# Symmetric attention scores taken from transposed blocks, and the work of a batch entry placed anew

## The diff under test

A batch entry's score matrix is symmetric, and so is its leaky form. The first four score tiles now stay in `score` (five buffers instead of two) and the mask, the sum and the exponential go to a tile `masked` of two buffers. A later tile computes only the 128-column blocks that no kept tile holds; the others are written into the PSUM tile by a TensorE transpose of the kept tile's block. Of the 64 blocks of an entry, 42 are computed and 22 transposed. With `KEPT` = 4, the matmuls of a slot are of 512 and 512 columns in slot 0, 384 and 512, 256 and 512, 256 and 384, and from slot 4 on 256 and 256.

The first period gets a loop of its own, in which the exponential of a tile is issued after the next tile's leaky pass. In later periods the attention is issued in four pieces (18 and 14 steps for the second half, 16 and 16 for the first) instead of six, the projection of the half 0 moves from slot 1 to slot 2, and it waits for one aggregated half instead of two. The rings of loaded adj tiles have three slots each (four, and two of double size, before). At the beginning `W_a` is loaded ahead of x and the first adj loads wait for x; at the end the last aggregation and projection are interleaved, the last normalisation is split between ScalarE and VectorE, and the last store between two queues. The output of `norm_squares` that nobody reads goes to `xp_t` in float32 instead of a bfloat16 tile.

```diff
-    NAT = 4
-    QUAD = 2
+    NAT = 3
+    QUAD = 3
+    KEPT = 4
...
+    def block_of(t):
+        return first_row(t) // P
+    def blocks(flat):
+        return flat.rearrange("p (b c) -> p b c", c=P)
...
             uses["u"].extend((("xT", k, 1), ("xp", k, 1)))
+        if k < B:
+            uses["u"].append(("xpT", k, 1))
         if j > 1:
             uses["u"].append(("w", j - 2, 0))
             uses["e"].append(("w", j - 2, 1))
         if k < B:
-            uses["u"].append(("xpT", k, 1))
             uses["e"].extend((("xsT", k, 0), ("xsT", k, 1)))
         if j > 0:
-            uses["u"].extend((("n", j - 1, 0), ("n", j - 1, 1)))
+            uses["u"].append(("n", j - 1, 0))
+            uses["u" if k < B else "e"].append(("n", j - 1, 1))
...
-        score = sb("score", [P, 2, N])
-        maskadd = sb("maskadd", [P, 2, N])
+        score = sb("score", [P, KEPT + 1, N])
+        masked = sb("masked", [P, 2, N])
...
+            def load_quad(m):
...
+                j, c = m // T, m % T
+                first = c % HT * QN + c // HT * P
                 for q in (0, 2, 1, 3):
-                    sp.dma_start(adj_quad[q * S:(q + 1) * S, n % QUAD].rearrange("r u b k -> r (u b) k"),
-                                 adj[j, c * QN:(c + 1) * QN, q * QN:(q + 1) * QN]
-                                 .rearrange("(b r) k -> r b k", r=S)).then_inc(quad_in[n % QUAD], 16)
+                    sp.dma_start(adj_quad[q * S:(q + 1) * S, m % QUAD],
+                                 adj[j, first:first + P, q * QN:(q + 1) * QN]
+                                 .rearrange("(b r) k -> r b k", r=S)).then_inc(quad_in[m % QUAD], 16)
...
             load_x(sp, 0, (0, 2))
+            sp.wait_ge(x_in[0], Q * 16)
             load_nat(0)
...
             def scores(j, i):
                 if i == 0:
+                    pe.wait_ge(xs_hi_ready, (j + 1) * 2)
+                if j + i > 0:
+                    pe.wait_ge(leaky_ready, j * T + i)
+                own = blocks(hi_lo(xs_hi, j))[:, block_of(i)], blocks(hi_lo(xs_lo, j))[:, block_of(i)]
+                hi, lo = blocks(hi_lo(xs_hi, j)), blocks(hi_lo(xs_lo, j))
+                done = [block_of(t) for t in range(min(i, KEPT))]
+                spans = {0: (slice(0, 4), slice(4, 8)), 1: (slice(1, 4), slice(4, 8)), 2: (slice(1, 4, 2), slice(4, 8)),
+                         3: (slice(1, 4, 2), slice(5, 8))}.get(i, (slice(1, 4, 2), slice(5, 8, 2)))
+                to = blocks(s_ps[:])
+                for cols in spans:
+                    pe.matmul(to[:, cols], own[0], hi[:, cols], start=True, stop=False)
+                if i == 0:
                     taken(("xsT", j, 0))
                     taken(("xsT", j, 1))
-                if j + i > 0:
-                    pe.wait_ge(leaky_ready, j * T + i)
-                rows_i = slice(first_row(i), first_row(i) + P)
-                hi, lo = xs_hi[:, j % 2], xs_lo[:, j % 2]
-                for hf in range(2):
-                    cols = slice(hf * HN, (hf + 1) * HN)
-                    pe.matmul(s_ps[:, cols], hi[:, rows_i], hi[:, cols], start=True, stop=False)
-                    pe.matmul(s_ps[:, cols], hi[:, rows_i], lo[:, cols], start=False, stop=False)
-                    mm = pe.matmul(s_ps[:, cols], lo[:, rows_i], hi[:, cols], start=False, stop=True)
+                for cols in spans:
+                    pe.matmul(to[:, cols], own[0], lo[:, cols], start=False, stop=False)
+                    mm = pe.matmul(to[:, cols], own[1], hi[:, cols], start=False, stop=True)
+                for t, col in enumerate(done):
+                    mm = pe.transpose(to[:, col], score[:, t, block_of(i) * P:(block_of(i) + 1) * P], ident[:])
                 mm.then_inc(score_full, 1)
...
                 dst, full = open_bank(("w", j, half))
                 taken(("n", j, half))
-                if j < B - 1:
-                    taken(("n", j, 1 - half))
...
                 for i in range(T):
                     scores(j, i)
                     if i == 0:
                         if nxt:
                             prep_xT(j + 1, 0)
                             prep_xT(j + 1, 1)
-                        if old:
-                            attend(j - 1, 1, 0, 12)
+                        attend(j - 1, 1, 0, 18)
                         if nxt:
                             prep_xp(j + 1, 0)
                     if i == 1:
                         if nxt:
                             prep_xp(j + 1, 1)
-                        if old:
-                            attend(j - 1, 1, 12, 18)
+                        attend(j - 1, 1, 18, C)
                         if nxt:
                             prep_gram(j + 1)
+                    if i == 2:
+                        if nxt:
+                            prep_xpT(j + 1, 0)
+                            prep_xpT(j + 1, 1)
                         if last:
                             project(j - 2, 0)
-                    if i == 2:
-                        if old:
-                            attend(j - 1, 1, 18, C)
-                        if nxt:
-                            prep_xpT(j + 1, 0)
-                            prep_xpT(j + 1, 1)
+                            if not nxt:
+                                project(j - 2, 1)
                     if i == 3:
                         if nxt:
                             prep_y(j + 1, 0)
-                        if old:
-                            aggregate(j - 1, 0, 0, HT)
+                        aggregate(j - 1, 0, 0, HT)
                     if i == 4:
                         if nxt:
                             prep_y(j + 1, 1)
-                        if old:
-                            attend(j, 0, 0, 12)
-                        if last:
+                        else:
+                            aggregate(j - 1, 1, 0, HT)
+                        attend(j, 0, 0, 16)
+                        if last and nxt:
                             project(j - 2, 1)
                     if i == 5:
-                        if old:
-                            attend(j, 0, 12, 26)
-                        else:
-                            attend(j, 0, 0, 12)
+                        attend(j, 0, 16, C)
                         if nxt:
                             prep_xsT(j + 1, 0)
                     if i == 6:
-                        if old:
-                            aggregate(j - 1, 0, HT, T)
-                            attend(j, 0, 26, C)
-                        else:
-                            attend(j, 0, 12, 22)
+                        aggregate(j - 1, 0, HT, T)
                         if nxt:
                             prep_xsT(j + 1, 1)
                     if i == 7:
-                        if old:
-                            aggregate(j - 1, 1, 0, T)
-                        else:
-                            attend(j, 0, 22, C)
+                        aggregate(j - 1, 1, 0 if nxt else HT, T)
             attend(B - 1, 1, 0, C)
             for half in range(2):
                 project(B - 2, half)
             for half in range(2):
                 aggregate(B - 1, half, 0, HT)
-            for half in range(2):
-                aggregate(B - 1, half, HT, T)
-            for half in range(2):
-                project(B - 1, half)
+            aggregate(B - 1, 0, HT, T)
+            aggregate(B - 1, 1, HT, HT + 2)
+            project(B - 1, 0)
+            aggregate(B - 1, 1, HT + 2, T)
+            project(B - 1, 1)
...
             def leaky(j, i):
                 act.wait_ge(score_full, j * T + i + 1)
-                if j * T + i >= 2:
-                    act.wait_ge(pt_ready, j * T + i - 1)
-                nc.scalar.activation(score[:, i % 2], s_ps[:], ACT.Prelu, alpha=SLOPE).then_inc(leaky_ready, 1)
+                if i > KEPT or j > 0:
+                    act.wait_ge(negv_ready, j * T + i if i > KEPT else (j - 1) * T + (i + 1 if i < KEPT else T))
+                nc.scalar.activation(score[:, kept(i)], s_ps[:], ACT.Prelu, alpha=SLOPE).then_inc(leaky_ready, 1)
             def exp_of_scores(j, i):
                 act.wait_ge(negv_ready, j * T + i + 1)
-                nc.scalar.activation(score[:, i % 2], score[:, i % 2], ACT.Exp, scale=-1.0,
+                nc.scalar.activation(masked[:, i % 2], masked[:, i % 2], ACT.Exp, scale=-1.0,
                                      bias=neg_max[:, j % 2, i:i + 1]).then_inc(exp_ready, 1)
...
+            act.dma_start(wa_sb[:], w_a).then_inc(wa_in, 16)
             load_x(act, 0, (1, 3))
-            act.dma_start(wa_sb[:], w_a).then_inc(wa_in, 16)
...
+            for i in range(T):
+                if i == 7:
+                    high_xsT(1, 0)
+                leaky(0, i)
+                if i > 0:
+                    exp_of_scores(0, i - 1)
...
-                    dve.wait_ge(negv_ready, k - 1)
-                nc.vector.tensor_scalar(maskadd[:, i % 2], adj_nat[:, k % NAT], 0.0, MASKED, ALU.is_le, ALU.mult
```

(152 more changed lines are left out.)

47 lines of the change are left out of this document (15 added, 32 removed).

## The program it belongs to

```python
Xp = x @ W_a
A = Xp @ Xp.T                      # symmetric, 1024 x 1024
mag = norm(A, axis=2)
A = A / (mag * mag.T)              # still symmetric
e = where(A >= 0, A, -0.2 * A)
att = softmax(where(adj > 0, e, MASK_VAL), axis=2)
x = layernorm(x + elu(att @ x + bias0))
x = layernorm(x + adj @ (x @ weight) + bias1)
```

## Where the time went without the edit

| what | value |
|---|---|
| time, median of 3 | 465.65 us |
| the profiled execution: time, span | 467.07 us, 465.3 us |
| TensorE matmul busy | 426.6 us, 92% |
| TensorE weight load busy (overlaps the matmuls) | 327.6 us, 70% |
| VectorE busy | 375.3 us, 81% |
| ScalarE busy | 255.9 us, 55% |
| GpSimd busy | 99.8 us, 21% |
| data moved by DMA | 89.20 MB, mean 192 GB/s |
| mean granted TensorE clock | 0.97 of full speed |

### Its profile

One profiled execution on the slowest core, in us unless ns is written; L12 is line 12 of the kernel. 1 busy time (PEld: TensorE's weight loads), 2 busy tenths in 40 slices (PEclk: granted clock), 3 DMA queues, 4 the chain that ended last, 5 costly groups with the idle time before them and its releaser, 6 DMA issues.

```text
span 465.3 us, 13211 instructions
## 1 busy us (share of the span) xinstructions
PE 426.6 (92%) x5456; PEld 327.6 (70%) x5456; DVE 375.3 (81%) x855; ACT 255.9 (55%) x418; POOL 99.8 (21%) x161
## 2 busy tenths in 40 slices
PE   6688779989998999999998999999998999699991
PEld 6676669765977669775977669775987767475841
DVE  0447788988889988999889988999789979968823
ACT  2255756573654765466664755476664755336252
POOL 0100001140102501135103501125103511015162
PEclk9788999999999999999999999999999999889996
DMA  9988318997699969996799979998499765934011
GB/s 232 239 228 206 115 48 186 238 244 197 173 251 239 243 152 226 218 247 205 212 246 234 226 178 236 232 230 242 116 229 246 194 184 168 274 105 121 20 45 45
DMA packets 88955, 89.20 MB, mean 192 GB/s; under 512 B 6464, under 2 KB 80704, under 8 KB 88896
## 3 DMA queue, kind: packets, MB, share of 16 engines
q1 hardware_dynamic: 88208, 88.04, 78.9%
q10 hardware_dynamic: 688, 0.33, 0.3%
HBM read 84.15 MB, written 4.19 MB: 190 GB/s over the span
## 4 chain that ended last, share of the span: by engine, by line
PE 63%; DVE 21%; issue 6%; ACT 6%; DMA 2%; POOL 1%; ACTq 0%; DVEq 0%; POOLq 0%
PE h_ps L363 17%; PE bank_u L377 17%; PE s_ps L341 5%; PE s_ps L343 5%; DVE score L717 4%; PE s_ps L342 4%; DVE p_t L727 4%; ACT score L526 3%; PE bank_e L299 3%; DVE adj_t L739 2%; DVE square L750 2%; PE bank_e L326 2%; PE bank_e L290 2%; DMA wa_sb<-in_L_gnn_W_a_dram 2%; PE bank_e L397 2%
## 5 line engine op out<-in xcount | busy, mean ns | idle before, releaser
L717 DVE CUSTOM_DVE_ANT_0 score<-score,maskadd 128x1024 f32<-128x1024 f32 x64 | 78.2, 1223 | 50.8 <-ACT score L526 50.8
L530 ACT ACTIVATE score<-score,neg_max 128x1024 f32<-128x1024 f32 x64 | 73.5, 1149 | 75.2 <-DVE neg_max L717 75.2
L377 PE MATMUL bank_u<-adj_t,x 128*128 128x512 f32 x240 | 106.8, 592 | 0.2 <-DVE z L801 0.2
L526 ACT ACTIVATE score<-s_ps 128x1024 f32<-128x1024 f32 x64 | 65.4, 1022 | 65.6 <-PE s_ps L343 64.3
L363 PEld LDWEIGHTS h_ps<-x_rep,p_t 32*128 32x128 f32 x3072 | 91.4, 188 | 13.5 <-issue 12.8
L363 PE MATMUL h_ps<-x_rep,p_t 32*128 32x129 f32 x3072 | 98.7, 276 | 1.2 <-issue 1.2
L377 PEld LDWEIGHTS bank_u<-adj_t,x 128*128 128x128 f32 x240 | 44.9, 190 | 48.7 <-issue 46.4
L739 DVE STREAM_TRANSPOSE adj_t<-adj_quad 128x1024 f32<-128x1024 f32 x64 | 78.3, 1231 | 0.2
L727 DVE STREAM_TRANSPOSE p_t<-score 128x1024 f32<-128x1024 f32 x64 | 77.7, 1214 | 0.6
L341 PE MATMUL s_ps<-xs_hi 128*128 128x512 f32 x128 | 60.9, 476 | 3.5 <-DVE xs_lo L758 2.1
L645 POOL TENSOR_SCALAR var_eps<-mv 128x4 f32<-128x4 f32 x32 | 10.2, 317 | 217.9 <-DVE mv L768 217.4
(11 more groups left out here) (88 smaller groups left out, 484.2 us busy)
## 6 DMA issues: line engine op xcount, KB each, us to landing
adj_nat<-in_adj_dram SPq DMA_DIRECT2D x64, 512.0 KB, 7.7
adj_quad<-in_adj_dram SPq DMA_DIRECT2D x112, 256.0 KB, 5.3
x_rep<-in_x_dram SPq DMA_DIRECT2D x96, 128.0 KB, 5.6
adj_quad<-in_adj_dram SPq DMA_DIRECT2D x32, 128.0 KB, 2.8
x_nat<-in_x_dram SPq DMA_DIRECT2D x30, 128.0 KB, 6.0
out_dram<-z SPq DMA_DIRECT2D x56, 64.0 KB, 3.1
out_dram<-x1b SPq DMA_DIRECT2D x8, 64.0 KB, 1.7
x_nat<-in_x_dram ACTq DMA_DIRECT2D x2, 128.0 KB, 3.6
```

Of the source, the lines that this page charges most:

```text
L377: mm = pe.matmul(dst[:], x1[:, m, :], adj_t[:, (j * 2 + half) % RING, m, :], start=(m == 0), stop=(m == T - 1))
L526: nc.scalar.activation(score[:, i % 2], s_ps[:], ACT.Prelu, alpha=SLOPE).then_inc(leaky_ready, 1)
L530: nc.scalar.activation(score[:, i % 2], score[:, i % 2], ACT.Exp, scale=-1.0, bias=neg_max[:, j % 2, i:i + 1]).then_inc(exp_ready, 1)
L717: nc.vector.tensor_tensor_reduce(score[:, i % 2], score[:, i % 2], maskadd[:, i % 2], -1.0, TOP, ALU.add, ALU.min, neg_max[:, j % 2, i:i + ...
```

## Timing with the edit

New time over old: 1.0148, so slower.

The changed kernel takes 471.88 us in the median of four runs (470.45 to 474.79), against 465.61 us for the kernel before; the ratio is 1.0148, with a 95% interval of 1.0086 to 1.0211. It is slower, by 1.5%; 454 us, in a range of 447 to 462, had been forecast.

What follows compares the result with a forecast made beforehand. The prediction took TensorE to bound the full periods. It summed 8.5 us (six full periods), 1 (first period), 1.5 (start) and 1.5 (end) to 12.5, less a tenth about 11.5, so 454 us, between 447 and 462.

Steps and rivals of the forecast that it cites:

- what TensorE is spared there counts almost in full, until VectorE's program order takes over: Full periods: TensorE, busy 51.78 of 53.00 us, sets the time, so work spared on it shortens the period almost in full.
- a tenth of the gain for waits: Whole kernel: a tenth off 12.5 us, for slots waiting on VectorE and smaller rings for the DMA queues; about 11.5 left.
- The strongest way to end slower: Rings of three tiles: late adj loads cost 1 us more than saved in seven periods, 473 us; chance of slower 0.07.
- What the transposed blocks save: Scores in full periods: 3.8 us spared, 2.4 us of transposes added, net 1.4 us an entry, 8.5 us in six periods.
- the start: Kernel start, waiting 7.39 us for W_a: loading it ahead of x lands it earlier, then x decides; 1.5 us gained.
- the first period: First period, not bound by TensorE: issuing the exponential a tile later shortens the leaky pass, maximum and exponential round; 1 us.
- the end: Kernel end, where normalisation and store follow the last projection one after the other: the change may give 1.5 us.

## Afterwards

### Why the prediction was wrong

**The main cause.** The kernel was forecast at 454 us and took 471.88. The change issues the attention of the second half (32 steps) in two pieces, behind the scores of slots 0 and 1, where it had stood in three, behind those of slots 0, 1 and 2. That alone cost about 20 us. Put back to three pieces, with all the rest of the change in place, the kernel took 451.12 us instead of 471.88; made alone in the kernel before, the two pieces took it from 465.16 to 482.88 us. The total of TensorE's work is the same in both orders. But the six steps that went from slot 1 to slot 0, and the fourteen from slot 2 to slot 1, stand ahead of the scores of slots 1 and 2 instead of behind them. The scores of slot 2 begin 13.7 us into a period, 11.5 in the kernel before and 10.5 with three pieces. Behind them only 0.9 us of transposes are left to cover the leaky pass, the maximum, the exponential and the copies. In each of five periods TensorE then idles 3.65 us at the projection, and goes on at a mean granted clock of 0.50 to 0.68 over the next 4.4 us. A period takes 55.5 us on average, of which it idles about 4, against 51.6 to 53.0 us with three pieces, of which it idles 1.6 to 2.7 at a clock of 1.00.

Idle time is the larger part of this. Between the four middle periods of the two kernels, 55.5 and 51.9 us on average, the idle time differs by 2.2 us and the busy time, for the same work, by 1.3 us. What the clock adds to a period is less than that, since some of it only fills later waits. With the projection put back alone, periods at 1.00 took 53.8 us and those at 0.97 took 54.1 and 54.3; with the two pieces made in the kernel before, it was 55.7 at 1.00 against 55.9 to 56.7 at 0.97.

The Trainium skill, page "TensorE: Matmul & The Clock Gate", section Part 1, says that "the default state is throttled, and activity releases the throttle". The trace agrees as far as it goes: 0.50 behind the gap of 3.65 us, then 1.00 again, and no fall where three pieces left a gap of 0.7 us at that place. The length of the gap doesn't settle it: with the projection put back, a gap of 2.55 us was followed by 1.00 in two periods and by a dip in the other three.

**The step that failed: "what TensorE is spared there counts almost in full, until VectorE's program order takes over".** The forecast went by the sum of TensorE's work in a period. It took off a tenth of the gain for waits, about 1 us (12.5 less a tenth is 11.3 and not the 11.5 that it used), and gave no line to the new order of the attention, though this was part of the change. A period bound by TensorE stays so only while each wait in it has work of TensorE's own in front of it. The profile before showed that this was tight: the leaky pass, the maximum and the exponential of a tile took 1.02, 1.22 and 1.15 us one after the other, with two copies of 0.6 us behind them, and the piece of attention that covered them took 3.4 us. With that piece moved ahead of the scores, the chain and not the sum of TensorE's work set the period: 55.5 us, where the forecast had 51.6.

**The strongest way to end slower was the wrong one.** It put the danger in the smaller rings of loaded tiles. In the changed kernel VectorE waited for a load of adj twice, 1.4 us in all. The time came out near what this rival gave (473 us) by chance, by another mechanism. Only with the projection and the pieces both put back did such waits grow, to eight and 4.7 us in all; the rings were never put back alone.

**What the transposed blocks save: right.** 1.4 us an entry had been forecast, 8.5 us for six full periods. With three pieces, computing all blocks took 0.9894 of the kernel before and transposing 22 of them 0.9716: 8.3 us, give or take 3. TensorE's busy time in a middle period fell by 1.4 us (51.4 to 50.0), and the period itself by 1.1 us where nothing else disturbed it (52.7 to 51.6). A 256-column product took 0.12 us and four score transposes 0.44 us, as was assumed. On the same page of the Trainium skill, Part 4 says that a transpose doesn't count as busy for the clock in the way a matmul does. No fall of the clock from the 22 transposes of an entry was seen here: with three pieces the middle periods stayed at 1.00.

**The ends: right in sum, uncertain one by one.** 1.5 us had been given to the start, 1 us to the first period and 1.5 us to the end. With three pieces and full scores, where neither the main cause nor the transposes act, 4.9 us of gain were left (ratio 0.9894, so 1.8 us either way), against 4.0 forecast.

At the start, the first transposes of entry 1 came at 21.8 us instead of 26.7. But a second kernel with the old start had them at 23.9, and six executions with the new one at 20.8 to 22.2, so the gain lies between 2 and 6 us. Part of the spread is the clock: over the first 16.55 us it was 0.90 in the kernel before and 1.00 in the changed kernel. The first period took 36.3 and 36.9 us with the old order and 34.3 to 38.1 in six executions with the new one: what the delayed exponential gives can't be read from them.

The last stretch, from the projection of the last entry but one, took 27.9 us in both executions of the old end and 26.3 to 26.4 in all six of the new one, the 1.5 us forecast. Ahead of it the new order lost some. TensorE waits 2.8 us for an add on VectorE before an aggregation, where it had waited 0.2, and the eight matmuls behind this wait then take 5.40 us instead of 3.70 in the changed kernel. From the last entry's first transposes to the end of the span it was 138.4 us before, and 140.6 with three pieces and full scores. So by these executions what was gained stands ahead of the last period, and that period with the end behind it gave none.

**The account.** By the ratios, each taken against the kernel before in the same batch of measurements: 465.2 - 4.9 (ends, rings and first period together) - 8.3 (transposed blocks) + 20.1 (two pieces instead of three) = 472.1 us. The terms are differences between measured kernels, so they close by construction, and the last two are uncertain by 3 to 4 us. Without the change in the pieces the forecast would have held: that kernel took 451.12 us, inside the range.

**The late projection is where the stall showed, and not its cause.** Put back alone, it left 467.76 us: the wait moved to the transposes of Xp, 2.55 us in each of five periods. With the copies on ScalarE moved ahead of the exponential, its own wait shrank from 3.65 to 1.2 us, and the kernel took 471.92 us, no less: 1.8 us came back at the attention of the first half, which waits for the tiles of slots 0 to 3, and the clock still fell. That the late start of a tile is behind both waits is read from the traces; no run moves the start without also moving the work that covers the wait. What the later slot is worth beside three pieces stays open; with the projection and the pieces both put back the runs lay between 448.6 and 457.7 us.

### What to carry to other kernels

Merging pieces of filler work (work that can stand at several places of an engine's order and covers its waits) isn't neutral on an engine that is 98% busy: for each wait of a period, write down which work of the same engine stands between the instruction that starts the chain and the one that needs it, and compare the two times. When removing the longest wait gives nothing back, look for the tile that started late. A piece of attention that stands ahead of a tile's scores delays everything that hangs on them; behind them, the same piece covers the wait for it.

### What the runs showed of the hardware

A gap of 3.65 us on TensorE, the same in five periods of the changed kernel, was followed by a mean clock of 0.50 to 0.68 over the next 4.4 us. A gap of 2.55 us (the kernel with the projection put back) was followed by 1.00 over the next 2 us in two periods and by 0.51 and 0.59 in two others. Two shorter gaps 10 us apart, 1.2 and 1.8 us (the kernel with the copies moved ahead), were followed by 0.65 over 4.3 us. Where TensorE idled 1.2 us in a period of 52.5 (the kernel before), the clock stayed at 1.00. So a shortened wait may leave the loss of clock where it was, and the length of a gap alone didn't tell whether the clock fell.
